# A vision-transformer block in one launch: q and k computed in column parts of 256 and 336 instead of two halves of 296, tokens of two tiles instead of three beside the loads, and image groups 3, 3, 3, 3, 2, 2

## The diff under test

- q and k are made in column parts 0 to 256 (two tiles) and 256 to 592 (three tiles), the parts that the experts use already. The rotary tables, the crosswise copies and the products follow; the second part begins inside an image (256 is 6 x 37 + 34), so its table slice is shifted by 34.
- `EARLY` is 2 instead of 3. The first two tiles' tokens are made in step with the six chunks; tile 2 gets a load of its own, behind the small operands.
- Tiles 2 and 3 of the tokens use banks 5 and 4 instead of 6 and 5. So the first q/k unit (banks 6 and 7) waits for no copy of tokens, and the second waits for four copies.
- The groups are 3, 3, 3, 3, 2, 2 images; scores wait for the q/k part that holds the group's last column.
- The order of the steps is written anew on every engine, in the experts' stage too (the same steps in another interleaving).

```diff
@@ -12,12 +12,10 @@
 IMAGES, PATCHES, TOKENS = 16, 36, 37
-HALVES = 2
-HT = IMAGES // HALVES * TOKENS
 T = IMAGES * TOKENS
-GROUPS = (3, 3, 2)
-NG = HALVES * len(GROUPS)
-GN = [g * TOKENS for g in GROUPS] * HALVES
+GROUPS = (3, 3, 3, 3, 2, 2)
+NG = len(GROUPS)
+GN = [g * TOKENS for g in GROUPS]
 G0 = [sum(GN[:g]) for g in range(NG)]
@@ -35,7 +33,7 @@
 WARM_UPS = 6
-EARLY = 3
+EARLY = 2
 ACT_RING = 8
@@ -44,6 +42,8 @@
 SPAN = max(z - a for a, z in SPANS)
+NS = len(SPANS)
+TURNS = max(a % TOKENS + z - a for a, z in SPANS)
 PIECES = ((0, 1), (2, 3), (4,))
@@ -63,8 +63,8 @@
         mask_f = sb("mask_f", [GMAX, GMAX])
-        cos_sb = sb("cos_sb", [P, HT])
-        sin_sb = sb("sin_sb", [P, HT])
+        cos_sb = sb("cos_sb", [P, TURNS])
+        sin_sb = sb("sin_sb", [P, TURNS])
         wo_hi = sb("wo_hi", [P, NH, HID], F32R)
@@ -113,7 +113,7 @@
         qk = sb("qk", [P, ROPED, T], F32, att)
-        swapped = sb("swapped", [P, 3, 2, HT], F32, att)
+        swapped = sb("swapped", [P, 3, 2, SPAN], F32, att)
@@ -242,7 +242,7 @@
-            return bank[(0, 1, 6, 5, 0)[i]]
+            return bank[(0, 1, 5, 4, 0)[i]]
@@ -255,7 +255,15 @@
             b, (first, second) = rope_unit(n)
-            return buf[:, first:second + 1:second - first, half(b)]
+            return buf[:, first:second + 1:second - first, span(b)]
+
+        def turned_half(n):
+
+            return swapped[:, n % 3, :, 0:width(rope_unit(n)[0])]
+
+        def twice(table, b):
+
+            return table[:, angles(b)].unsqueeze(1).broadcast_to([P, 2, width(b)])
@@ -267,8 +275,22 @@
-        def half(b):
-            return slice(b * HT, (b + 1) * HT)
+        def span(b):
+
+            return slice(*SPANS[b])
+
+        def width(b):
+
+            return SPANS[b][1] - SPANS[b][0]
+
+        def angles(b):
+
+            a, z = SPANS[b]
+            return slice(a % TOKENS, a % TOKENS + z - a)
+
+        def span_of(g):
+
+            return 0 if G0[g] + GN[g] <= SPANS[0][1] else 1
@@ -375,8 +393,7 @@
                 pool.wait_ge(qk_swapped, n + 1)
-                nc.gpsimd.tensor_tensor(swapped[:, n % 3], swapped[:, n % 3],
-                                        sin_sb[:].unsqueeze(1).broadcast_to([P, 2, HT]), ALU.mult).then_inc(qk_sin, 1)
+                nc.gpsimd.tensor_tensor(turned_half(n), turned_half(n), twice(sin_sb, rope_unit(n)[0]), ALU.mult).then_inc(qk_sin, 1)
@@ -398,14 +415,14 @@
                 qkv_low(n)
-            for n in range(0, 9):
+            for n in range(0, 10):
                 sine(n)
             normalise(0, 0)
             normalise(0, 1)
+            sine(10)
+            sine(11)
             normalise(1, 0)
             normalise(1, 1)
-            for n in range(9, 12):
-                sine(n)
             normalise(2, 0)
@@ -471,9 +488,9 @@
                     act_e.wait_ge(qk_roped, n - 2)
-                ps = rope_banks(n)
-                nc.scalar.activation(swapped[0:64, n % 3], ps[64:128, :, 0:HT], ACT.Copy)
-                nc.scalar.activation(swapped[64:128, n % 3], ps[0:64, :, 0:HT], ACT.Copy).then_inc(qk_swapped, 1)
+                ps, t = rope_banks(n), width(rope_unit(n)[0])
+                nc.scalar.activation(swapped[0:64, n % 3, :, 0:t], ps[64:128, :, 0:t], ACT.Copy)
+                nc.scalar.activation(swapped[64:128, n % 3, :, 0:t], ps[0:64, :, 0:t], ACT.Copy).then_inc(qk_swapped, 1)
@@ -527,88 +544,87 @@
-            qkv_high(0)
             inv_std(0)
             inv_std(1)
+            qkv_high(0)
             keep_tokens(0)
             qkv_high(1)
             inv_std(2)
             turned_high(0)
+            turned_high(1)
+            inv_std(3)
+            qkv_high(2)
             keep_tokens(1)
-            qkv_high(2)
             keep_tokens(2)
-            turned_high(1)
-            turned_high(2)
-            inv_std(3)
             qkv_high(3)
             keep_tokens(3)
+            swap(0)
             inv_std(4)
-            swap(0)
+            turned_high(2)
+            swap(1)
             keep_tokens(4)
-            swap(1)
-            wo_high()
             turned_high(3)
-            keep_v(0)
             turned_high(4)
             swap(2)
-            swap(3)
+            wo_high()
+            for n in range(3, 8):
+                swap(n)
+            keep_v(0)
             keep_v(1)
+            swap(8)
+            swap(9)
             keep_v(2)
-            for n in range(4, 8):
-                swap(n)
+            exps(0, 0)
             keep_v(3)
-            exps(0, 0)
-            swap(8)
             exps(0, 1)
-            exps(1, 0)
+            swap(10)
+            swap(11)
             keep_v(4)
             keep_v(5)
+            exps(1, 0)
+            keep_pT(0, 0)
+            keep_pT(0, 1)
             exps(1, 1)
-            keep_pT(0, 0)
-            swap(9)
-            keep_pT(0, 1)
-            swap(10)
             heads_high(0, 0)
             heads_high(0, 1)
-            swap(11)
+            exps(2, 0)
             keep_pT(1, 0)
+            exps(2, 1)
             keep_pT(1, 1)
-            exps(2, 0)
-            exps(2, 1)
             heads_high(1, 0)
...
@@ -704,13 +722,13 @@
                 dve.wait_ge(qk_swapped, n + 1)
-                nc.vector.tensor_tensor(pair_of(qk, n), rope_banks(n)[:, :, 0:HT],
-                                        cos_sb[:].unsqueeze(1).broadcast_to([P, 2, HT]), ALU.mult).then_inc(qk_cos, 1)
+                b = rope_unit(n)[0]
+                nc.vector.tensor_tensor(pair_of(qk, n), rope_banks(n)[:, :, 0:width(b)], twice(cos_sb, b), ALU.mult).then_inc(qk_cos, 1)
             def rope_add(n):
                 dve.wait_ge(qk_cos, n + 1)
                 dve.wait_ge(qk_sin, n + 1)
-                nc.vector.tensor_tensor(pair_of(qk, n), pair_of(qk, n), swapped[:, n % 3], ALU.add).then_inc(qk_roped, 1)
+                nc.vector.tensor_tensor(pair_of(qk, n), pair_of(qk, n), turned_half(n), ALU.add).then_inc(qk_roped, 1)
@@ -847,135 +865,135 @@
             norm_apply(0)
+            norm_apply(1)
             norm_stats(2)
-            norm_apply(1)
+            norm_stats(3)
             norm_apply(2)
             turned_low(0)
-            norm_stats(3)
             turned_low(1)
-            turned_low(2)
             norm_apply(3)
             norm_stats(4)
+            cosine(0)
             norm_apply(4)
-            cosine(0)
+            turned_low(2)
             cosine(1)
-            rope_add(0)
-            wo_low()
             cosine(2)
+            for n in range(0, 3):
+                rope_add(n)
+            cosine(3)
             turned_low(3)
             turned_low(4)
-            cosine(3)
-            for n in range(1, 4):
-                rope_add(n)
             cosine(4)
+            rope_add(3)
+            rope_add(4)
             cosine(5)
-            rope_add(4)
             rope_add(5)
             cosine(6)
+            rope_add(6)
+            cosine(7)
+            wo_low()
             less_max(0, 0)
+            cosine(8)
             less_max(0, 1)
-            rope_add(6)
+            inv_sum(0, 0)
+            cosine(9)
+            for n in range(7, 10):
+                rope_add(n)
+            inv_sum(0, 1)
+            cosine(10)
             less_max(1, 0)
-            cosine(7)
-            cosine(8)
-            inv_sum(0, 0)
-            rope_add(7)
+            cosine(11)
             less_max(1, 1)
-            inv_sum(0, 1)
+            rope_add(10)
+            rope_add(11)
             inv_sum(1, 0)
-            rope_add(8)
+            less_max(2, 0)
             inv_sum(1, 1)
-            cosine(9)
...
@@ -1075,18 +1091,18 @@
                 if n % PAIRS == 0:
-                    pe.wait_ge(lo_made, tiles_with((b + 1) * HT))
+                    pe.wait_ge(lo_made, tiles_with(SPANS[b][1]))
                 if n >= 2:
                     pe.wait_ge(qk_cos, n - 1)
-                else:
-                    pe.wait_ge(h_kept, 3 + n)
+                elif n == 1:
+                    pe.wait_ge(h_kept, 4)
                 for j, head in enumerate(heads):
                     if n < PAIRS:
                         pe.wait_ge(qkv_lo_made, QKV_ORDER.index(head * D // CHUNK) + 1)
                     cs = slice(head * D, (head + 1) * D)
-                    last = three(rope_banks(n)[:, j, 0:HT],
-                                 [(wqkv_hi[:, k, cs], wqkv_lo[:, k, cs], hnT_hi[:, k, half(b)], hnT_lo[:, k, half(b)])
+                    last = three(rope_banks(n)[:, j, 0:width(b)],
+                                 [(wqkv_hi[:, k, cs], wqkv_lo[:, k, cs], hnT_hi[:, k, span(b)], hnT_lo[:, k, span(b)])
                                   for k in range(KH)])
@@ -1106,7 +1122,7 @@
-                pe.wait_ge(qk_roped, PAIRS * (g // len(GROUPS)) + (c + 1) * PAIRS // 2)
+                pe.wait_ge(qk_roped, PAIRS * span_of(g) + (c + 1) * PAIRS // 2)
                 if g == 0:
@@ -1125,7 +1141,7 @@
                 elif g == 2:
```

(262 more changed lines are left out.)

11 lines of the change are left out of this document (2 added, 9 removed).

## What the kernel has to compute

```python
tokens = einsum('bnd,ed->bne', patchify(x, 16), W) + b          # 16 x 36 x 256
h = concat([cls, tokens], axis=1) + pos_embedding               # 16 x 37 x 256
# attention: 8 heads, 4 key/value heads, head size 128, causal within an image
n = layernorm(h)
q, k, v = n @ Wq, n @ Wk, n @ Wv
q = q * cos + rotate_half(q) * sin
k = k * cos + rotate_half(k) * sin
h = h + (softmax(mask(q @ k.T / sqrt(128))) @ v) @ Wo
# experts: 2 shared and 16 routed (top 4), hidden size 128
n = layernorm(h)
gate = top4(softmax(n @ router_w.T))
h = h + sum(gelu(n @ shared_up.T) @ shared_down.T) \
      + sum(gate[e] * (gelu(n @ routed_up[e].T) @ routed_down[e].T) for e in range(16))
```

## The kernel as it stood

| | before |
|---|---|
| time, median of 3 runs | 157.64 us (157.21 to 158.39) |
| profiled execution, its own time | 157.14 us |
| its span | 155.4 us |
| TensorE busy | 147.8 us (95%), mean granted clock 0.997 |
| VectorE busy | 117.6 us (76%) |
| ScalarE busy | 101.9 us (66%) |
| GpSimd busy | 61.6 us (40%) |
| chain that ended last | TensorE 75%, VectorE 8%, DMA 5%, ScalarE 5% |

### Profiler output for the unedited kernel

The page is one execution under the profiler, slowest core; times in us unless marked ns, Lnnn a source line. Parts: engine busy times, 40 slices in busy tenths (PEclk is TensorE's granted clock), DMA queues, the critical chain, the costliest instruction groups (busy, mean ns, idle before and its releaser), DMA issues.

```text
span 155.4 us, 3279 instructions
## 1 busy us (share of the span) xinstructions
PE 147.8 (95%) x1089; PEld 138.3 (89%) x1089; DVE 117.6 (76%) x370; ACT 101.9 (66%) x290; POOL 61.6 (40%) x50
## 2 busy tenths in 40 slices
PE   6999989999999999999979999999999999999990
PEld 1887688899989998998969999999999999999990
DVE  0036886997887599758675656799999995999993
ACT  0304989964999988999785295995462934755310
POOL 0004898347748773244129100270532452235000
PEclk9999999999999999999999999999999999999998
DMA  5999900000000049960000000000000000000004
GB/s 154 347 375 370 371 20 0 0 0 2 6 0 0 0 141 422 418 245 0 2 0 4 0 0 0 0 4 2 2 0 4 0 2 0 0 4 0 4 2 156
DMA packets 5747, 11.88 MB, mean 76 GB/s; under 512 B 914, under 2 KB 3682, under 8 KB 5602
## 3 DMA queue, kind: packets, MB, share of 16 engines
q1 hardware_dynamic: 4434, 9.91, 17.2%
q10 hardware_dynamic: 1296, 1.75, 3.2%
HBM read 11.05 MB, written 0.61 MB: 75 GB/s over the span
## 4 chain that ended last, share of the span: by engine, by line
PE 75%; DVE 8%; DMA 5%; ACT 5%; SPq 3%; issue 2%; POOL 0%; DVEq 0%; POOLq 0%
PE bank L1027 62%; DMA wqkv_sb<-w_qkv 5%; DVE h L817 4%; PE bank L1144 4%; PE bank L1116 4%; PE bank L1132 2%; PE bank L1051 2%; ACT probs L487 2%; PE bank L1168 1%; PE bank L1071 1%; SPq L241 1%; SPq L238 1%; SPq L338 1%; ACT wqkv_hi L433 1%; ACT probsT L496 1%
## 5 line engine op out<-in xcount | busy, mean ns | idle before, releaser
L394 POOL TENSOR_TENSOR exp_lo<-ffn_sb,exp_hi 128x512 fp32r<-128x512 f32 x18 | 23.3, 1301 | 42.1 <-ACT exp_hi L509 42.0
L817 DVE SCALAR_TENSOR_TENSOR h<-bank,gate,h 128x256 f32<-128x256 f32 (+1 forms) x80 | 32.5, 473 | 1.5 <-PE bank L1027 1.3
L1027 PE MATMUL bank<-exp_lo,act_hi 128*128 128x256 f32 (+1 forms) x90 | 25.3, 281 | 0.0
L1027 PE MATMUL bank<-exp_hi,act_lo 128*128 128x256 f32 (+1 forms) x90 | 25.2, 280 | 0.0
L1027 PE MATMUL bank<-exp_hi,act_hi 128*128 128x256 f32 (+1 forms) x90 | 25.2, 280 | 0.0
L797 DVE TENSOR_TENSOR act_lo<-act,act_hi 128x256 fp32r<-128x256 f32 (+1 forms) x36 | 18.9, 548 | 4.9 <-ACT act_hi L521 4.5
L378 POOL TENSOR_TENSOR swapped<-swapped,sin_sb 128x592 f32<-128x592 f32 x12 | 17.8, 1485 | 11.3 <-ACT swapped L476 11.3
L1027 PE MATMUL bank<-hnT_hi,exp_hi 128*128 128x256 f32 (+1 forms) x72 | 21.8, 303 | 0.0
L1027 PE MATMUL bank<-hnT_hi,exp_lo 128*128 128x256 f32 (+1 forms) x72 | 21.5, 299 | 0.0
L1027 PE MATMUL bank<-hnT_lo,exp_hi 128*128 128x256 f32 (+1 forms) x72 | 21.5, 298 | 0.0
L518 ACT ACTIVATE act<-bank 128x256 f32<-128x256 f32 (+1 forms) x36 | 15.1, 419 | 9.2 <-PE bank L1027 9.0
(11 more groups left out here) (92 smaller groups left out, 371.1 us busy)
## 6 DMA issues: line engine op xcount, KB each, us to landing
ffn_sb<-w_ffn SPq DMA_DIRECT2D x6, 768.0 KB, 9.1
wqkv_sb<-w_qkv SPq DMA_DIRECT2D x4, 512.0 KB, 8.5
wo_sb<-w_o SPq DMA_DIRECT2D x1, 1024.0 KB, 11.0
x_sb<-xT ACTq DMA_DIRECT2D x3, 192.0 KB, 5.0
x_sb<-xT SPq DMA_DIRECT2D x3, 192.0 KB, 5.0
out<-h SPq DMA_DIRECT2D x2, 256.0 KB, 2.1
wp_sb<-wpT SPq DMA_DIRECT2D x3, 128.0 KB, 4.1
wp_sb<-wpT ACTq DMA_DIRECT2D x3, 128.0 KB, 5.3
```

The source lines that it names most:

```text
L394: nc.gpsimd.tensor_tensor(exp_lo[:, e % SPLIT_RING, :], ffn_sb[:, e, :], exp_hi[:, e % SPLIT_RING, :].bitcast(F32), ALU.subtract).then_inc ...
L817: last = nc.vector.scalar_tensor_tensor(h[r, i, :], y, gate[r, i, one], h[r, i, :], ALU.mult, ALU.add)
L1027: last = nc.tensor.matmul(ps, a, b, start=(n == 0 and m == 0), stop=(n == len(pairs) - 1 and m == 2 and not more))
```

## Expected

The prediction took TensorE, busy for 147.8 of 155.4 us, to bound the kernel, so only idle time could change. Its terms summed as 157.6 - 0.7 - 0.8 + 0.2 = 156.3 us, with 154.9 to 158.1 us for 8 in 10.

## Measured

Faster: a run takes 0.75% less time than it did.

The changed kernel takes 156.49 us (median of 12 runs, 156.17 to 157.23). The kernel before takes 157.57 us over 12 runs beside it (157.14 to 158.40). The ratio is 0.9925 with a 95% interval of 0.9907 to 0.9942, so the change gains 1.1 us, 0.75%.

The account below looks back on a forecast made before the run.

Parts of the forecast that it names:

- the band: Whole kernel: chances of faster by over 1% 0.40, within 1% 0.46, slower by over 1% 0.14.
- That TensorE's work stays the same: All of TensorE: 256 and 336 columns add up to twice 296, with the same group counts; only idle time changes.
- The start, counted as 0.7 us: Up to the first q/k unit: an early chain needing only two tiles, counted as 0.7 us gained.
- wait of 0.93 us for the third tile's low part: Ahead of the first q/k unit: a 0.93 us idle piece of TensorE that the change can remove.
- 0.6 us of idle time: Before the added rows: TensorE through the chunks at about 9.4 us, operand ready at an estimated 10.0 us, some 0.6 us idle.
- misread the new order: Before the first q/k unit: third and fourth tiles' tokens were said to lie between the two tiles' turning and the unit.
- the 5.5 us that scaling by two thirds gave: Beside the chunks at the start: two tiles' products take only two thirds of 8.29 us, 5.5 us.
- The gap at 80 us, counted as 0.8 us: Wait for hn at 80 us: another transposition and a 0.96 us attention step before the turning gain 0.8 us.
- New waits in the q/k stage, counted as 0.2 us: q/k stage: banks held through copies and cosine product, fewer value products between units; 0.2 us lost.
- The split of w_o: q/k stage: ScalarE has this large split there too, given among the reasons for the 0.2 us lost.
- The feared 0.3 us on every unit: q/k units from the third on: copies and exponentials compete on ScalarE from 30 to 60 us, banks held some 0.3 us.
- The 159.0 us that the prediction gave for that case: Whole kernel, strongest opposite case: held banks on every unit from the third plus 0.6 us lost at the start; no separate chance.

## Looking back

### Why the prediction was right in its sum, and which of its terms missed

The prediction was 156.3 us (154.9 to 158.1), within 1% as the likeliest outcome. Measured were 156.49 us against 157.57 us. The direction, the range and the band held. That the sum came so close is partly luck: the start gave more than its term, the attention stage less, and a loss in the experts' stage was left out. "Lost" below is the time of TensorE beyond the usual distance between two starts of each kind of product.

**Main cause.** The gain comes from the start. TensorE lost 2.21 us up to the first q/k product before and 1.17 us after, 1.04 us less; the later stages moved by +0.26, -0.40 and +0.49 us and took 0.35 us of it back. With the start alone put back, the changed kernel took 158.59 us, 2.0 us more than with it. Neither of two parts of the change brings this gain without the other. With two tiles' tokens beside the loads, but q and k in halves of 296 (so three tiles needed first) and the old orders, the kernel took 157.63 us against 157.76 us of the kernel before: no gain clear of noise. With parts of 256 (two tiles needed first), but three tiles' tokens beside the loads, it took 158.05 us: 1.4 us more than the changed kernel. The first lets the statistics of the first two tiles begin at 10.6 us instead of 12.4 us; the second lets the first q/k unit use that. How much of the second is the narrower unit and how much the new order around it was not measured.

**That TensorE's work stays the same.** Right. 1089 products at the usual distance of their kind sum to 143.5 us in both kernels. The busy time rose from 147.8 to 148.8 us all the same: some five more records ran at half pace in the trace of after, and each counts as busy for 0.2 us more.

**The start, counted as 0.7 us, measured 1.04 us in the traces.** The mechanism was right: the wait of 0.93 us for the third tile's low part went away. Both sides of this term were too small. Against the gain the prediction set 0.6 us of idle time until the operand of the added rows (the last product of each tile's tokens, `tokens_added`) is ready, at an estimated 10.0 us. The first added row started at 10.17 us, and TensorE lost 1.24 us up to it where it had lost 0.34 us before, 0.9 us more. Behind it TensorE lost nothing, where it had lost 1.9 us. Lines of before show two places of that loss, and those of after the same steps:

```profile
14.82 0.47 PE L1059 MATMUL bank<-aux_parts,aux_pick 128*128 128x256 f32 x1
15.47 0.41 PE L1071 MATMUL bank<-ident,hn 128*128 128x128 f32 x2 [0.18 <-DVE hn L691]
...
18.87 0.36 PE L1059 MATMUL bank<-aux_parts,aux_pick 128*80 128x256 f32 x1
```

```profile
15.64 0.47 PE L1075 MATMUL bank<-aux_parts,aux_pick 128*128 128x256 f32 x1
15.95 0.60 PE L1087 MATMUL bank<-ident,hn 128*128 128x128 f32 x4
16.38 2.75 PE L1067 MATMUL bank<-wp_sb,x_sb 128*80 128x256 f32 x12
```

From 18.87 us to the first q/k product at 20.16 us passed 1.29 us, where 0.12 us is usual, so the listed wait of 0.93 us is worth 1.1 to 1.2 us. The first tile's turning came 0.65 us behind the product ahead of it; the prediction left that wait out, and the distance is 0.31 us after. The prediction also misread the new order: the tokens of the third and fourth tiles stand ahead of the two turnings, and only those of the fifth between them and the unit.

The products beside the chunks were not the 5.5 us that scaling by two thirds gave: they took from 3.72 to 10.17 us, because the first of them ran at half pace. The windows from 4.5 us on show it, of before and then of after (window, us, busy us and records of TensorE, granted clock, DMA share, GB/s):

```profile
4.50:6.20 1.70, 1.70 (x10) 1.00 0.99 326
```

```profile
4.50:6.20 1.70, 1.70 (x5) 1.00 1.02 330
6.50:8.20 1.70, 1.70 (x10) 1.00 1.06 325
```

In the same 1.7 us, one execution ran 10 records and the other 5. The distance between two starts fell from 0.427 to 0.216 us at 4.4 us in the trace of before and at 6.3 us in that of after. The warm-up products of 512 columns ahead of them also stood 0.427 us apart, which is 1.2 GHz. The granted clock reads 1.00, the level of 2.4 GHz, in all these windows, so it has to be read from the distances here. The Trainium skill, "TensorE: Matmul & The Clock Gate", section "What's actually happening", has the array at 1.2 GHz until it has been busy for a while and says that the number of slow products varies from run to run of one kernel; the traces agree, with the change of pace anywhere from 4.0 to 6.8 us in eight executions.

This half pace costs the two kernels differently. With three tiles beside the chunks the operand is ready 0.8 us or more before TensorE comes to it, so a late change of pace delays all that follows: the first added row started at 11.87 us when the pace changed at 4.4 us, and at 12.89 us when it changed at 6.6 us (the changed kernel with its start put back). With two tiles the first added row started 0.15 us behind the operand in all five traces of such kernels, whatever the pace, so an early change of pace brings nothing. When the changed kernel ran with groups of 3, 3, 2, 3, 3, 2, the pace changed at 4.0 us, and the timeline shows where the time went:

```profile
3.71 2.00 PE L1058 MATMUL bank<-wp_sb,x_sb 128*128 128x256 f32 x8
6.16 3.71 PE L1058 MATMUL bank<-wp_sb,x_sb 128*128 128x256 f32 x16 [0.45 <-DMA x_sb<-xT]
10.32 0.47 PE L1075 MATMUL bank<-aux_parts,aux_pick 128*128 128x256 f32 x2 [0.44 <-DVE aux_parts L850]
```

It waited for a chunk and for the operand, and the added rows started at 10.32 us, no earlier than at the slow pace (10.17 us). So the predicted idle time is real: three of the five traces show it as a wait of 0.3 to 0.4 us, and in the two others products at half pace fill it. The fastest execution of before, the traced one, had its change of pace at 4.4 us. That fits the medians being 0.33 us further apart than the two traces; it was not measured by itself. With a late change of pace on both sides (6.6 and 6.3 us), the old start lost 2.87 us and the new one 1.17 us, 1.7 us less.

**The gap at 80 us, counted as 0.8 us, measured 0.4 us for the whole stage.** The wait for the normalised tile (0.8 us at 80 us) left the list of waits, as forecast: the turning there came 1.11 us behind the product ahead of it before and 0.32 us after. But the attention stage lost only 0.40 us less. Ahead of the attention steps TensorE lost 0.9 us more than before, the longest at 60.0 us, where it waited for ScalarE's copy of the turned probabilities. The prediction had no term for such new waits. The lines of before, then of after:

```profile
80.58 0.44 PE L1071 MATMUL bank<-ident,hn 128*128 128x128 f32 x2 [0.82 <-DVE hn L691]
```

```profile
60.03 1.02 PE L1160 MATMUL bank<-probsT,v_sb 111*128 111x222 f32 x4 [0.17 <-ACT probsT L513]
...
79.56 0.44 PE L1087 MATMUL bank<-ident,hn 128*128 128x128 f32 x2
```

The prediction put it all down to the new order, but the groups count too. With groups of 3, 3, 2, 3, 3, 2 and all else as in the changed kernel, the stage lost 3.18 us, more than before, and the kernel took 157.05 us, 0.45 us more. Order and groups belong together here, and how the 0.4 us divide between them stays open.

**New waits in the q/k stage, counted as 0.2 us, measured 0.26 us.** Right in size, and its one long wait is of the kind forecast. The chain that ended last shows it, of after (start us, us, what):

```profile
19.13 1.44 PE bank L1043 x12
20.58 0.02 issue
20.60 0.60 ACT swapped L492
21.21 0.60 ACT swapped L493
...
21.90 0.70 DVE qk L726
...
22.65 1.69 PE bank L1043 x12
```

The third unit starts when the first one's cosine product has freed its banks, 0.37 us behind the product ahead of it where 0.12 us is usual. The split of w_o has no part in it, as it stands behind the third unit's copies. A narrow unit holds TensorE for 1.44 us and its banks for 2.0 us more. The feared 0.3 us on every unit did not come. The 159.0 us that the prediction gave for that case do not follow from its figures: ten units at 0.3 us and 0.6 us at the start on top of 157.6 us make 161.2 us, or 160.4 us with the gap at 80 us taken off.

**The experts' stage, not counted at all, cost 0.49 us.** This omission and the oversized attention term hid the undersized start. The prediction saw that the order was rewritten there and gave it no term. TensorE lost 0.39 us in that stage before and 0.88 us after, half of the difference at one start, 0.37 us behind the one before it where 0.12 us is usual:

```profile
100.18 0.28 PE L1043 MATMUL bank<-exp_hi,act_lo 128*128 128x256 f32 x1
100.55 0.31 PE L1043 MATMUL bank<-exp_hi,act_hi 128*80 128x256 f32 x1
```

With the order of before put back from the fifth output product on, the stage lost 0.39 us again and the kernel took 156.13 us, 0.4 us less by its ratio; the intervals of the two ratios overlap.

In the traces the start, the attention stage, the q/k stage and the experts' stage measure -1.04, -0.40, +0.26 and +0.49 us, in sum -0.69 us, and the tail gives 0.1 us more, where the prediction had -0.7, -0.8, +0.2 us and nothing.

### What to carry to other kernels

Before a stage that waits for the last of several inputs, ask two things together: how few inputs its first unit needs, and when the chain that makes just those can begin. Either without the other gave nothing here. When one engine is busy for 95% of the span, count the distance of each of its starts to the usual one of its kind, stage by stage. Gaps of under 0.3 us that no list of waits shows made up the 0.5 us lost in the experts' stage. Stages behind the start that two kernels share agreed within 0.03 us, but the start itself, with the same instructions, lost 1.2 to 2.3 us in four traces, so a single pair of traces sizes it poorly.

### What the runs showed of the hardware

- Products ran at half pace (0.427 us between starts of 512 columns bf16, and of an fp32 token record of 256 columns) up to between 4.0 and 6.8 us of the span, though TensorE had been busy since 1.19 us, and with a granted clock of 1.00 in the rows. The six warm-up products were over before the pace changed in all eight traces; the first token product starts at 3.7 to 3.9 us.
- A step that waits for a load can hide this: with two tiles beside the chunks the added rows began at 10.17 us when the pace changed at 6.3 us and at 10.32 us when it changed at 4.0 us, each time 0.15 us behind their operand.
- The load and split of a small operand can come late by itself. In the run with the experts' order of before, the added rows waited 0.42 us for it and started at 11.32 us, 1.15 us later than in the changed kernel, with the same instructions up to there. That execution took 157.12 us, the other five of the same kernel 155.83 to 156.26 us.

```profile
11.32 0.47 PE L1074 MATMUL bank<-aux_parts,aux_pick 128*128 128x256 f32 x2 [0.42 <-DVE aux_parts L848]
```
